# GpSimd's subtraction of a 1024-column row, in one operation or in four of 256 columns

**Profiler page.** How to read it: one execution, slowest core, us unless ns; L and a number is a source line. 1 busy time by engine, 2 the same in 40 slices (tenths; PEclk the granted TensorE clock), 3 DMA queues, 4 the chain that set the end, 5 groups by cost and what they waited for, 6 DMA issues and landing times.

```text
span 2464.6 us, 61439 instructions
## 1 busy us (share of the span) xinstructions
PE 2208.6 (90%) x15101; PEld 1925.7 (78%) x15101; DVE 2042.8 (83%) x4125; ACT 1682.1 (68%) x4864; POOL 1249.4 (51%) x1492
## 2 busy tenths in 40 slices
PE   6677667898998889988999898899999999999999
PEld 2222225888888888888888788789999999999999
DVE  4999114898898998988988888878888888888887
ACT  4455446777777777777777777766676676676675
POOL 0993503656666656656666665634334334334332
PEclk9999999999999999999999999999999999999999
DMA  8999998788877878878878877767777777777776
GB/s 323 363 411 360 346 334 307 264 268 268 271 267 264 279 264 268 277 264 266 278 267 272 270 266 257 260 206 215 216 215 217 216 214 217 217 214 217 216 215 190
DMA packets 278052, 648.07 MB, mean 263 GB/s; under 512 B 31362, under 2 KB 146308, under 8 KB 278020
## 3 DMA queue, kind: packets, MB, share of 16 engines
q1 hardware_dynamic: 259012, 578.49, 72.7%
q10 hardware_dynamic: 19008, 69.21, 6.9%
HBM read 328.82 MB, written 318.77 MB: 263 GB/s over the span
## 4 chain that ended last, share of the span: by engine, by line
PE 45%; issue 23%; POOL 16%; DMA 5%; ACTq 4%; ACT 3%; DVE 2%; SPq 1%; POOLq 1%; DVEq 0%
PE bank L891 8%; PE bank L893 8%; PE bank L892 8%; PE bank L860 6%; PE bank L873 5%; PE bank L933 5%; POOL outer L465 4%; PE bank L925 4%; POOL x_lo L488 3%; ACTq L519 3%; DMA toep<-k_scratch 3%; POOL e_rev L472 3%; POOL e_mat L470 3%; POOL par L462 2%; DVE decay L797 1%
## 5 line engine op out<-in xcount | busy, mean ns | idle before, releaser
L891 PE MATMUL bank<-t_hi,u_hi 128*128 128x256 f32 x1024 | 362.2, 354 | 119.2 <-DVE decay L797 119.2
L785 DVE TENSOR_TENSOR u_lo<-bank,u_hi 128x512 fp32r<-128x512 f32 x512 | 350.9, 685 | 101.3 <-ACT u_hi L598 101.1
L780 DVE TENSOR_TENSOR t_lo<-toep,t_hi 128x256 fp32r<-128x256 f32 x256 | 308.1, 1203 | 122.6 <-ACT t_hi L619 122.6
L607 ACT ACTIVATE state<-bank 128x128 f32<-128x128 f32 x768 | 214.3, 279 | 276.3 <-PE bank L925 180.7
L462 POOL COPY par<-table 128x72 f32 (+1 forms) x256 | 119.1, 465 | 549.1 <-PE bank L893 491.1
L933 PE MATMUL bank<-toep,u_odd 128*128 128x128 f32 x2048 | 395.3, 274 | 0.0
L544 ACT ACTIVATE row_y<-bank 128x512 f32<-128x512 f32 x512 | 303.5, 593 | 113.0 <-PE bank L860 112.8
L860 PE MATMUL bank<-row_x,w_sel 128*128 128x512 f32 x528 | 269.7, 635 | 117.7 <-ACT w_sel L520 104.3
L797 DVE COPY_PREDICATED decay<-mask,bank 128x512 f32<-128x512 uint8 x512 | 373.5, 730 | 0.8 <-PE bank L893 0.6
L465 POOL TENSOR_TENSOR outer<-par 128x256 f32<-128x256 f32 x512 | 316.9, 640 | 20.5
L891 PEld LDWEIGHTS bank<-t_hi,u_hi 128*128 128x128 f32 x1024 | 196.2, 192 | 164.3 <-DVE t_lo L780 128.2
(11 more groups left out here) (145 smaller groups left out, 6259.9 us busy)
## 6 DMA issues: line engine op xcount, KB each, us to landing
row_x<-in_x SPq DMA_DIRECT2D x256, 512.0 KB, 6.3
decay<-x_scratch SPq DMA_DIRECT2D x256, 512.0 KB, 5.6
out<-decay SPq DMA_DIRECT2D x256, 512.0 KB, 3.4
x_scratch<-row_y ACTq DMA_DIRECT2D x132, 512.0 KB, 6.2
x_scratch<-row_y SPq DMA_DIRECT2D x124, 512.0 KB, 3.8
toep<-k_scratch SPq DMA_DIRECT2D x256, 128.0 KB, 4.7
k_scratch<-k_pad SPq DMA_DIRECT2D x128, 192.0 KB, 5.7
b_scratch<-b_whole SPq DMA_DIRECT2D x128, 128.0 KB, 3.6
```

Source lines behind the costliest of these rows:

```text
L780: v.tensor_tensor(t_lo[j][:, :], toep[j][:, :], t_hi[j][:, :].bitcast(fp32), ALU.subtract).then_inc(toep_split, 1)
L785: v.tensor_tensor(u_lo[j % 2][:, blocks, :], t_bank[q][:, :].rearrange("s (k b) -> s k b", b=B), u_hi[j % 2][:, blocks, :].bitcast(fp32), ...
L891: mm(to, w_hi, m_hi, start=start, stop=False, skip_group_check=True)
```

**Old kernel.**

| what | value |
|---|---|
| median of 3 executions | 2457.66 us (2444.89 to 2466.77) |
| the profiled execution, its span | 2466.76 us, 2464.6 us |
| busy share of the span: TensorE, VectorE, ScalarE, GpSimd | 90%, 83%, 68%, 51% |
| DMA engines, busy share: 0 to 400 us, 400 to 1600 us, 1600 us to the end | 95%, 80%, 72% |
| GpSimd, 420 to 1600 us, mean of one: w_lo 128 columns, e_mat 256 columns | 466 ns, 795 ns |
| VectorE, 420 to 1600 us, mean of one: e_lo, 256 columns | 916 ns |
| GpSimd idle before w_lo, 410 to 1600 us, until ScalarE's x_hi | 436.4 us, 123 times |
| TensorE's weight loads idle until t_lo, 410 to 1600 us | 126.7 us, 81 times |

**Reference program.**

```python
W = weights[condition]                         # (B, 128, 128)
x = x + einsum('bct,bcd->bdt', x, W)           # rows: one product per batch row
mask = (arange(L) < length[:, None])
u_m = x * mask[:, None, :]
K = 2.0 * einsum('hn,hnl->hl', Cs, exp(dtA * arange(L))).real
y = irfft(rfft(u_m, n=2*L) * rfft(K, n=2*L))[..., :L]
y = (y + u_m * D[:, None]) * mask[:, None, :]
x = x + y                                      # channels: one convolution per channel
```

**Modification.** The low half of the row is made in four operations of 256 columns, one after another and with no wait between them; the last one signals `row_split`. `w_lo`, the buffers and all the other instructions stay.

```diff
+PIECE = 256
...
                 pool.tensor_tensor(w_lo[i][:, :], w_sel[j][:, :], w_hi[i][:, :].bitcast(fp32), ALU.subtract)
-                pool.tensor_tensor(x_lo[i][:, :], row_x[j][:, :], x_hi[i][:, :].bitcast(fp32), ALU.subtract).then_inc(row_split, 1)
+                for at in range(0, SEG, PIECE):
+                    cols = slice(at, at + PIECE)
+                    last = pool.tensor_tensor(x_lo[i][:, cols], row_x[j][:, cols], x_hi[i][:, cols].bitcast(fp32), ALU.subtract)
+                last.then_inc(row_split, 1)
```

**After the run.** Run time went down by 3.1%.

The changed kernel took 2387.22 us against 2462.22 us for the kernel before on the same chip: a ratio of 0.969, 95% interval 0.961 to 0.977. One of the four executions of the changed kernel took 4124.72 us at a granted clock of 0.853, where the others had 0.991 to 0.994; the ratio leaves it out. A second comparison on another chip gave the same ratio (0.969, interval 0.964 to 0.974; 2382.67 against 2468.98 us). The prediction was 2333 us, with a range of 2295 to 2395: the direction and the way in which the change works held, but of the 125 us that it promised 75 came, and 86 in the second comparison.

What follows compares the result with a forecast made beforehand. The bound was taken as the load, ScalarE, VectorE, store loop, with t_lo held by GpSimd's x_lo. Saving 1.1 us over 123 steps, 135 us, less 10 for DMA: 2458 - 125 = 2333 us, range 2295 to 2395.

Steps and rivals of the forecast that it cites:

- VectorE gets in at a boundary: In rows beside channels, VectorE's two-input SBUF operations wait only for the GpSimd operation under way; t_lo falls to some 0.9 us.
- The strongest case against it: Back-to-back pieces keep VectorE out for all four, the loop grows 0.6 us, about 2510 us; slower was given 0.03.
- the prices of the parts: Per step beside channels: t_lo some 0.9 us, e_lo about 0.8, GpSimd's four pieces 3.0 us for 2.4.
- a step near 8.6: Step with a row beside a channel: 8.83 us less about 0.25, saving about 1.1 x 123 = 135 us.
- GpSimd's longer row as "hidden": Four pieces take 3.0 us for 2.4 on GpSimd, at no cost, since it idles 2.5 to 3.7 us a step.
- 0.7 us of step for each us less: Rate for t_lo and e_lo stalls: 0.9 us of step for 1.3 us of stall, from two neighbouring steps.
- the 3.4 us: t_lo and e_lo together in a channel with t_lo held; predicted to become 1.7 us, against 2.1 with t_lo not held.
- 135 less 10 for transfers: Saving over 123 steps, less 10 us given back as DMA engines go from 80% busy to near 90%.

**Why the prediction was right in its mechanism, and too large.**

**The main cause.** A step is one channel with one row beside it. It goes round a loop of load, halving on ScalarE, t_lo on VectorE, and what needs t_lo. In the kernel before, t_lo waited for the one long operation of GpSimd under way, x_lo over 1024 columns (2431 ns), and took 2070 ns on average where its plain length is 0.42 us. In four pieces it waits for one of them: it took 745 ns, and the step fell from 9.76 to 8.99 us. That this is the cause, and not the count of operations or when the row ends, was shown by four operations with a first one of 976 columns: t_lo took 2020 ns on average again, although e_lo was short (743 ns), and the kernel took 2491.28 us against 2499.09 for the kernel before, a ratio of 0.997 instead of 0.969.

**Right: VectorE gets in at a boundary.** The prediction said that a waiting operation of VectorE is let in when a GpSimd operation ends, even if the next is queued. The strongest case against it was that pieces issued back to back keep VectorE out for all four. They did not: in one step of the changed kernel t_lo started at 1115.30 us, 0.11 us after the first piece, and ended at 1116.26, while the four pieces ran until 1118.43. The Trainium skill, on the page "SBUF — State Buffer", section "Who interferes with whom", says that VectorE and GpSimd share one pair of ports as an exclusive lock for a whole instruction, and that a VectorE instruction with two SBUF inputs contends with a GpSimd one that reads SBUF. The trace agrees with this: t_lo (two SBUF inputs) took 0.42 to 2.67 us in the kernel before, depending on what it met, while u_lo, which has one input in SBUF and one in PSUM, took 682 ns before and 679 after.

**Right: the prices of the parts.** t_lo was put at about 0.9 us and took 0.75, e_lo at 0.8 and took 0.69. GpSimd's four pieces were put at 3.0 us and took 3.1 to 3.25.

**The steps that failed: "a step near 8.6", and GpSimd's longer row as "hidden".** The prediction took 0.7 us of step for each us less of t_lo and e_lo, read from two neighbouring steps of 9.73 and 8.83 us, and went on with that rate. It also counted from the 3.4 us that the two operations take in a step where t_lo is held, although their means are 2.07 and 0.92 us, 2.99 together. Measured: 1.54 us less in the two gave 0.77 us of step, which is 0.5. The two steps were not typical: in the kernel before, the 17 steps from 420 to 1500 us whose t_lo took under 0.7 us lasted 9.54 us on average, the 92 others 9.80. From the first x_lo to the last the traces differ by 91 us, where 125 were counted (135 less 10 for transfers); 34 us of the miss are here. The other 16 lie outside this stretch and in the scatter from one execution to the next: the setup alone was 13 us later in the profiled one, and on the second chip 86 us came instead of 75. The prediction called the 0.6 us that GpSimd's row grows by hidden, as GpSimd has idle time. GpSimd did keep idle time (its wait for the next row went from 3.5 to 2.2 us a step), but VectorE paid. Two things bear on the difference:

- The four pieces last 0.6 to 0.8 us longer than the one operation, so GpSimd's tables (outer, e_mat, e_rev), which follow them, now lie beside VectorE's six small matrix operations and hold them. These went from 2.43 to 3.35 us a step, and the three s_lo by 0.2 us more. Of 1.54 us taken off VectorE 1.1 came back on VectorE in another place. The rows of the kernel before had the sign of it: r_tmp, whose neighbour m_tmp of the same size took 274 ns, took 731. Besides, VectorE now waits 0.15 us a step for par, GpSimd's copy behind the pieces, which it did not before. That VectorE is then nearly full was seen where transfers were relieved by loading half of each row: it was busy 769 of 800 us, 16.0 of the other 31 us were the wait for par, the steps were nearly equal at 8.9 us, and about 0.46 us a step less of TensorE moved the time by 7 us, within its uncertainty. With the half load and that relief of TensorE, leaving three of the four pieces out took the matrix operations to 2.32 us and the wait for par to nothing, and brought the step from 8.88 to 8.67 us and the ratio from 0.957 to 0.943. How much of this is the holds and how much the wait was not told apart.
- Transfers held the step as before. The DMA engines' share went from 80 to 87%. Loading half of each row gave 19 us in the changed kernel (at the edge of what the intervals can tell), and 24 us in the kernel before, so they are a part of both loops and not a limit that the change created; the 10 us that the prediction set aside for them as a new cost are not confirmed as such.

**Not the cause: TensorE.** Its busy share rose from 90 to 99% of the stretch from 600 to 1400 us, which looks like the new limit. With one of three products of each row left out, about 0.46 us a step, the changed kernel's ratio was 0.967 against 0.969.

**What stays open.** With VectorE, TensorE and the transfers all relieved the step was still 8.67 us. Half of t_lo's wait there was for toep's transfer; whether the latency of that loop or ScalarE's order sets the rest was not tried.

**What to carry to other kernels.**

Where VectorE and GpSimd both work on SBUF, an operation's length was, in these runs, also about the longest time that it held the other engine: split the long one if the other engine's short one is on the loop, and price it by the piece it meets. Then follow the operations that come behind the split one, since a longer total moves them against the other engine's program; here 1.1 of 1.5 us of holds only changed places. Idle time on the engine that pays does not make a longer total hidden: ask who waits for what comes behind it. A rate of step per us saved is read from the mean of many steps and not from two, and a busy share near 100% is tested by taking work away.

**What the runs showed of the hardware that was not expected.**

- One-input operations of VectorE from SBUF to SBUF are held by GpSimd as well: m_tmp, 128 columns scaled by a column, took 274 ns in the kernel before and 613 ns after, 761 ns with four operations of which the first has 976 columns. The prediction had spoken of two-input operations alone. The same section of the Trainium skill's page "SBUF — State Buffer" counts tensor_scalar in its two-port modes among those that contend, and these rows agree.
- The masked copy from PSUM (COPY_PREDICATED, 512 columns) was not held: 727 ns on average before and 733 after, and none from 420 to 1500 us took more than 749 ns.
- The hold seems to work both ways: x_lo's pieces have a median of 792 ns in the changed kernel, and of 740 where only the first of the four is computed. That VectorE's operations cause this is read from the overlap and was not tested by itself.
- Which engine is ahead is set by fractions of a microsecond. In the kernel before, from 420 to 1500 us, t_lo took 0.42 to 0.49 us when it started up to 0.16 us ahead of x_lo; those 12 steps took 8.79 to 11.46 us (median 9.5). In the steps in which it started 0.01 to 0.05 us behind, it took 2.6 us or more, and they took 9.71 to 10.31 us. With half of each row's load left out of the kernel before, the two kinds came clearly apart: 46 steps with a t_lo under 0.7 us lasted 8.92 us on average, the 68 others 9.80.
